# SyncE's weight and tail transfers held until TensorE has made the following slot's last value projection

## The edit

After a slot's value blocks are issued, SyncE waits until TensorE has made the last value projection of the following slot. Everything behind that point in SyncE's program comes later: layer 1's tail pieces, the next layer's weights, the remaining tail pieces, and the transfers of the following slots. No transfer is added, dropped or resized.

```diff
@@ -291,6 +291,7 @@
                     if s == 1:
                         sp.wait_ge(D["stored"], 32)
                     window_values(s)
+                    sp.wait_ge(projected[5], min(s + 2, SLOTS))
                     if i == 0:
                         tail_piece(1, s)
                     for c in ((2, 3, 0), (1, 4, 5), (), ())[t]:
```

## The computation

```python
def attn_layer(x, Wqkv, qs, ksc, Wo):
    q, k, v = jnp.split(x @ Wqkv, 3, -1)          # then split into 16 heads
    q = l2norm(q) * qs                            # qs, ksc: the layer's scales
    k = l2norm(k) * ksc
    freqs, scale = rotary_tables(n)
    cos, sin = (jnp.cos(freqs), jnp.sin(freqs))
    q = q * cos * scale + rotate_half(q) * sin * scale
    inv = 1.0 / scale
    k = k * cos * inv + rotate_half(k) * sin * inv
    out = local_attention(q, k, v)                # windows of 32, looking one window back
    return out.reshape(b, n, INNER) @ Wo
...
for i in range(6):
    x = attn_layer(shift_tokens(x), Wqkv[i], q_scale[i], k_scale[i], Wo[i]) + x
    x = ffn_layer(shift_tokens(x), ln_g[i], ln_b[i], W1[i], b1[i], W2[i], b2[i]) + x
```

## Where the time went without the edit

| | |
|---|---|
| time, median of 3 runs | 526.32 us (524.79 to 528.24) |
| the profiled execution | 528.78 us |
| its span on the slowest core (core 5) | 526.6 us (cores 521.6 to 526.6) |
| granted TensorE clock of the cores | 0.974 to 0.986 |
| TensorE matmul / weight load busy | 491.2 us (93%) / 420.7 us (80%) |
| VectorE / ScalarE / GpSimd busy | 409.0 us (78%) / 424.8 us (81%) / 309.2 us (59%) |
| chain that ended last | PE 29%, POOL 29%, issue 29%, ACT 5%, DVE 4%, DMA 2% |

### Its profile

How to read it: one execution, slowest core, us unless ns; L and a number is a source line. 1 busy time by engine, 2 the same in 40 slices (tenths; PEclk the granted TensorE clock), 3 DMA queues, 4 the chain that set the end, 5 groups by cost and what they waited for, 6 DMA issues and landing times.

```text
span 526.6 us, 20025 instructions; the slowest of 8 cores (521.6 to 526.6 us)
## 1 busy us (share of the span) xinstructions
PE 491.2 (93%) x7966; PEld 420.7 (80%) x7966; DVE 409.0 (78%) x721; ACT 424.8 (81%) x918; POOL 309.2 (59%) x288
## 2 busy tenths in 40 slices
PE   4758799999999999999999999999999898989995
PEld 1546698999989999898998999989998786845554
DVE  3777599899998999988999899998999644443343
ACT  3455489888988889988899888998888776699995
POOL 5665487855797559885588765896755100006640
PEclk9959899999999999999999999999999998989999
DMA  6935433334554333453334543335532200000000
GB/s 166 213 95 136 112 86 102 92 108 109 85 124 124 109 98 82 125 151 85 112 71 120 154 115 88 80 100 155 141 98 57 69 3 1 1 2 1 0 2 10
DMA packets 28283, 47.14 MB, mean 90 GB/s; under 512 B 5152, under 2 KB 7072, under 8 KB 28192
## 3 DMA queue, kind: packets, MB, share of 16 engines
q1 hardware_dynamic: 28192, 45.87, 34.4%
HBM read 20.29 MB, written 0.13 MB: 39 GB/s over the span
## 4 chain that ended last, share of the span: by engine, by line
PE 29%; POOL 29%; issue 29%; ACT 5%; DVE 4%; DMA 2%; SPq 1%; POOLq 0%; ACTq 0%; DVEq 0%
POOL qk L1373 14%; POOL qk L1379 8%; POOL w_split L1353 6%; DMA raw<-in_wqkv 2%; PE ps_s L545 2%; PE ps_s L419 2%; PE ps_f L460 2%; PE ps_o L557 2%; PE ps_f L437 2%; POOL table L1366 2%; PE ps_s L395 2%; PE ps_gg L557 1%; PE ps_gg L545 1%; PE ps_gg L496 1%; PE ps_gg L334 1%
## 5 line engine op out<-in xcount | busy, mean ns | idle before, releaser
L1373 POOL TENSOR_TENSOR qk<-products 128x512 f32<-128x512 f32 x96 | 122.4, 1286 | 69.2 <-DVE xs_low L1019 67.2
L1379 POOL TENSOR_TENSOR qk<-qk,rnorm 128x512 f32<-128x512 f32 x96 | 98.4, 1044 | 39.0 <-ACT rnorm L762 35.7
L1071 DVE TENSOR_TENSOR products<-ps_gg,table 128x1024 f32<-128x1024 f32 x71 | 85.0, 1216 | 2.1 <-ACT square L753 1.7
L711 ACT ACT_TABLE_LOAD x53 | 68.0, 1283 | 1.7 <-PEq L1493 0.7
L1392 POOL TENSOR_TENSOR v_block<-v_block 128x514 f32<-128x514 f32 x21 | 24.3, 1155 | 74.3 <-ACT v_block L886 73.2
L1077 DVE TENSOR_REDUCE norm<-square 128x8 f32<-128x512 f32 x96 | 62.9, 676 | 0.9 <-ACT square L753 0.8
L1353 POOL TENSOR_TENSOR w_split<-raw,w_split 128x512 fp32r<-128x512 f32 x36 | 46.1, 1283 | 10.3 <-ACT w_split L735 10.3
L332 PE MATMUL ps_gg<-w_split,xs_high 128*128 128x512 f32 (+1 forms) x139 | 50.5, 363 | 0.7 <-issue 0.6
L753 ACT ACTIVATE square<-ps_gg 128x512 f32<-128x512 f32 x71 | 42.2, 594 | 7.7 <-PE ps_gg L334 7.7
L437 PE MATMUL ps_f<-oT,tail 128*128 128x128 f32 x384 | 48.3, 280 | 0.0
L419 PE MATMUL ps_s<-v_block,pT 128*32 128x128 f32 (+1 forms) x1824 | 47.3, 257 | 0.0
(11 more groups left out here) (246 smaller groups left out, 1264.6 us busy)
## 6 DMA issues: line engine op xcount, KB each, us to landing
v_block<-v SPq DMA_DIRECT2D x144, 128.0 KB, 2.4
raw<-in_wqkv SPq DMA_DIRECT2D x42, 256.0 KB, 4.6
tail<-in_tail SPq DMA_DIRECT2D x24, 272.0 KB, 4.5
v_block<-v SPq DMA_DIRECT2D x84, 64.0 KB, 2.0
v_block<-v_block SPq DMA_DIRECT2D x2, 512.0 KB, 9.7
qks<-in_qks SPq DMA_DIRECT2D x6, 128.0 KB, 5.7
tail<-in_last SPq DMA_DIRECT2D x4, 176.0 KB, 3.4
rope<-in_rope SPq DMA_DIRECT2D x1, 512.0 KB, 7.6
```

The lines of the kernel that those rows point to most:

```text
L711: nc.scalar.preload_act_table_set(name)
L1071: nc.vector.tensor_tensor(products[:, c, :, :].rearrange("p k (h e) -> p k h e", e=E), heads(bank_of(s, c)).unsqueeze(1).to_broadcast([P, ...
L1373: nc.gpsimd.tensor_tensor(split(qk[:, c, :]), split(products[:, c, 0, :]), split(products[:, c, 1, :])[:, :, ::-1, :], ALU.add).then_inc(a ...
L1379: nc.gpsimd.tensor_tensor(part, part, rnorm[:, s % 2, c, :].unsqueeze(2).to_broadcast([P, 8, E]), ALU.mult).then_inc(scaled[c], 1)
```

## Expected

Late scales were taken to stall GpSimd's rotary table and so TensorE at four changes of layer: 4 x 7 = 28 us, plus 1 to 2 us for the clock, giving 555 us, range 548 to 563.

## Timing with the edit

Run time went up by 5.5%.

With the change the kernel takes 555.62 us (median of 4 runs, 554.30 to 556.46) beside 526.80 us of the kernel before in the same comparison (524.79 to 528.24): 28.8 us more, ratio 1.055 with a 95% interval of 1.052 to 1.059. The profiled execution took 554.30 us, with a span of 552.1 us on its slowest core, core 1.

What follows compares the result with a forecast made beforehand.

Steps and rivals of the forecast that it cites:

- Where the issue moves to: SyncE, slot 3 of a layer: the next layer's scales, issued at 134.51 before, can't come before the last value projection's end, 143.99.
- The idle of TensorE: At each of four changes of layer, TensorE waits for GpSimd's scaled chunks: 4.5 + 4.2 - 2.3 = 6.4 us.
- The landing: Time from the issue of the late scales until they land, in a queue empty of value blocks: taken as 4.5 us.
- the GpSimd part: GpSimd's work from the rotary table's start to the first scaled chunk: 4.2 us.
- What follows the gap: Some 0.6 us per change for semaphores and GpSimd's later scaling; a lower granted clock, 1 to 2 us in all.
- both small terms: Semaphores and GpSimd's later scaling, some 0.6 us per change; granted clock falling in the gaps, 1 to 2 us in all.
- The sum: 6.4 us idle plus some 0.6 make 7 us per change of layer; 4 x 7 = 28 us, plus the clock.
- a range for the clock: The granted clock may fall in the four TensorE gaps: a further 1 to 2 us in all.
- Nothing is given back: Nothing else is ready for TensorE during the gap, so each stall of 7 us is paid in full.
- The other side: Overlooked slack hides landings and stalls, clear queues shrink the table's 6.0 us wait: near 523 us; faster by over 1%: 0.02.

## Looking back

### Why the prediction was right

**What the cause is.** Not the weights or the tail, which the change speaks of, but the scales, which stand behind the new wait in SyncE's program. GpSimd can't make its rotary table for the first slot of layers 2 to 5 without them, and it makes that table ahead of the head scaling that TensorE waits for. With the scales alone held and all else as before, the kernel took 556.5 us; with everything held but the scales, 526.9 us, where the kernel before took 525.9 and the changed one 555.6. The main cause is thus shown from both sides: the loss of 28.8 us hangs on four transfers of 128 KB, to within the 0.5% that the runs can tell apart.

**Where the issue moves to.** The prediction said that the scales can't be issued ahead of the last value projection's end. They were issued 0.03 us after it (140.52 against 140.49), 9.5 us later in the slot than before.

**The idle of TensorE.** It was put at 6.4 us for each of four changes of layer: 4.5 us until the scales land, 4.2 of GpSimd work up to the first scaled chunk, less 2.3 of TensorE work. The landing took 3.5 to 4.0 us, with the DMA engines almost idle when the scales were issued (busy share 0.12 in the 5 us up to the gap); the GpSimd part took 148.71 - 144.49 = 4.2 us with the semaphore. The four gaps on core 1 were 5.77, 5.53, 5.40 and 5.85 us. This term was 0.6 to 1.0 us too large, mostly by the landing.

**What follows the gap.** It was put at 0.6 us per change for the semaphores and GpSimd's lateness, and at 1 to 2 us in all for the clock. The slot after the gap took 1.65 us more (18.13 against 16.48, the mean of all cores and the four changes). The clock really halves: the granted clock was 1.00 ahead of the gap and 0.50 in the first 4 us of work behind it. The Trainium skill, TensorE: Matmul & The Clock Gate, section "Part 1: The HAM clock gate", describes this as a gate with two levels that activity opens and idling closes; the trace agrees, with 1.00 ahead of the gap and 0.50 behind it. The stretch from the first transpose to the weighing took 5.94 us where the same work took 3.68 before, but most of these 2.26 us is given back: in a kernel with 22 extra matmuls in each gap, which kept the clock at 1.00, the slot after the gap still took 17.58 us in the same mean, so only 0.55 us went and 1.1 remained. At the one change of core 1 where that slot had no other gap, 0.76 went (17.31 against 18.07) and 0.98 remained over the 16.33 of the kernel before, with 1.1 us of waits for GpSimd in it. So both small terms were too low: GpSimd's lateness is 1.0 to 1.1 us per change, and the clock some 0.55 to 0.76, 2 to 3 us in all.

**The sum.** 7 us per change and a range for the clock gave 555 us. The slots themselves show 5.80 us in the one with the gap and 1.65 in the next, 7.45 per change and 29.8 for four. The idle time was put about 0.6 too high and what follows it some 0.5 to 0.8 too low. These misses nearly cancelled, so that the sum came within 1 us is luck; that it lay near 555 is not. On core 1 the first change took 8.9 us more; 1.04 us of that is a gap that the profile puts on no engine.

**Nothing is given back.** With the new wait in slot 6 alone, which makes the scales of one layer late, the kernel took 534.0 us beside 525.9: 8.1 us for one stall, and on core 1 all slots after the two that it lengthened took their old 15.8 to 16.3 us each. None was shorter than before, so the loop had no slack to catch up in.

**The other side.** The prediction allowed that slack would hide the stalls and that calmer queues would help, to 523 us. Neither came. With all but the scales held the ratio was 1.002 (0.999 to 1.005): the weights and tail pieces had a slot to spare, and issuing them later gained nothing that these runs show.

What stays open is the opening. In the profiled executions, the time from the rotary table of slot 3 to that of slot 4 (mean of the cores) is 20.0 us in the kernel before and 16.0 to 16.3 in every kernel with the wait from the start on. That is why the profiled executions before and after, whose core spans average 524.5 and 550.0 us, differ by less than 29.8. But the profiled execution of the kernel before is a long one. Over twelve later runs of it the core spans average 521.0 us, and over nine of the kernel with the scales issued ahead of the wait 520.6, so the usual run gains little there, if anything. What stalls the opening is not shown.

### What to carry to other kernels

A wait that is put into an engine's program holds all that stands behind it, not only the line that it is meant for. List everything behind it, with who reads it and when; the smallest transfer can be the critical one, and here its reader had shown it by already waiting 2.86 us for it. If large transfers are to be delayed, issue the small late-bound ones first. The Trainium skill, DMA: Bandwidth & Descriptors, section "Rules for kernel authors", has the general rule for overlap: issue the DMA early, do compute, and wait on its semaphore late. This case agrees: with the scales issued ahead of the wait the loss went from 28.8 us to about 1 us (526.9 beside 525.9), which the runs can't tell from nothing.

A stall is sized as landing plus the work between the landed data and the waiting engine, less what that engine can still do; in a loop with no slack it is paid in full, once for each time that it happens. Here the slot behind the stall took a further 1.65 us, because the engine that came late was still behind and the clock had fallen.

### What the runs showed of the hardware

Filling an idle gap to hold the clock up is not free. At the gap it worked as meant (granted clock 1.00 instead of 0.50, the next slot 0.55 us shorter in the mean), but 88 extra matmuls, each recorded twice, brought "issue" gaps from 2.4 to 10.5 us on one core, up to 2.1 us each and mostly ahead of the score matmuls, at places where nothing had been added. The kernel with them took 560.4 us, 1.068 times the kernel before in its comparison, more than the 555.6 us and 1.055 of the one whose clock halves. What makes these gaps was not tested.

A 128x128x128 product in fp32 is recorded as two matmuls of 0.11 us each: 44 of them filled 9.8 us.
